# A decoder layer's expert tiles: products beside products on TensorE, and one weight copy moved to GpSimd

**Trace summary.** The page is one execution under the profiler, slowest core; times in us unless marked ns, Lnnn a source line. Parts: engine busy times, 40 slices in busy tenths (PEclk is TensorE's granted clock), DMA queues, the critical chain, the costliest instruction groups (busy, mean ns, idle before and its releaser), DMA issues. The chain is left out here.

```text
span 188.9 us, 4477 instructions
## 1 busy us (share of the span) xinstructions
PE 162.6 (86%) x1429; PEld 87.2 (46%) x1429; DVE 133.5 (71%) x523; ACT 104.7 (55%) x211; POOL 90.6 (48%) x186
## 2 busy tenths in 40 slices
PE   7899799999999999999998976998873879999960
PEld 2375376434344444444453344667753324444540
DVE  1775599888797979797564469788377749798620
ACT  3155757484857666666658342566543325576650
POOL 6283046544435343444355424487840478734342
PEclk9999999999999999999999999999985599999995
DMA  4997683504040413000000389111110033310000
GB/s 126 266 252 236 145 196 117 153 5 125 10 122 24 106 36 95 2 2 5 0 2 5 76 382 421 65 55 33 57 56 31 26 85 82 100 36 14 31 21 12
DMA packets 10835, 17.06 MB, mean 90 GB/s; under 512 B 1858, under 2 KB 8900, under 8 KB 10556
## 3 DMA queue, kind: packets, MB, share of 16 engines
q1 hardware_dynamic: 9596, 14.81, 25.9%
q0 software_dynamic: 800, 1.84, 3.3%
q10 hardware_dynamic: 416, 0.13, 0.3%
HBM read 12.97 MB, written 3.80 MB: 89 GB/s over the span
## 5 line engine op out<-in xcount | busy, mean ns | idle before, releaser
L740 DVE CUSTOM_DVE_ANT_0 scored<-ps,late_keys 128x512 bf16<-128x512 f32 (+3 forms) x128 | 56.5, 488 | 11.0 <-PE ps L1054 9.9
L440 ACT ACTIVATE probs<-ps 128x1024 f32<-128x1024 f32 (+3 forms) x64 | 41.9, 697 | 22.8 <-PE ps L1054 22.5
L615 POOL TENSOR_SCALAR_AFFINE_SELECT probs<-probs 128x256 f32<-128x256 f32 x64 | 25.9, 408 | 38.3 <-ACT probs L440 37.6
L1054 PE MATMUL ps<-ks,qs 72*128 72x512 bf16 (+3 forms) x128 | 33.6, 304 | 3.8 <-DVE mx L740 2.8
L1054 PE MATMUL ps<-qs,ks 74*128 74x512 bf16 (+3 forms) x128 | 26.9, 299 | 0.1
L1054 PE MATMUL ps<-probs,vg 128*32 128x512 f32 (+3 forms) x256 | 23.9, 445 | 0.3 <-POOL probs L615 0.2
L1054 PEld LDWEIGHTS ps<-ks,qs 72*128 72x128 bf16 x128 | 10.1, 97 | 22.0 <-DVE mx L740 17.2
L650 POOL DMA_INDIRECT probs<-rows_dram,token_at x10 | 11.5, 1149 | 10.9 <-DVE token_at L994 8.2
L656 POOL DMA_INDIRECT out<-probs,token_at x10 | 10.4, 1039 | 12.3 <-DVE probs L1014 11.3
L1033 DVE COPY ks<-qs 128x704 f32 x30 | 14.5, 538 | 1.2 <-DVE unit_expert L997 0.8
L1054 PEld LDWEIGHTS ps<-qs,ks 74*128 74x128 bf16 x128 | 11.8, 98 | 7.1 <-ACT probs L440 1.1
(11 more groups left out here) (185 smaller groups left out, 320.1 us busy)
## 6 DMA issues: line engine op xcount, KB each, us to landing
qs<-in_gate_up SPq DMA_DIRECT2D x1, 2816.0 KB, 9.3
qs<-q_parts_dram SPq DMA_DIRECT2D x21, 96.0 KB
ks<-k_parts_dram SPq DMA_DIRECT2D x21, 96.0 KB
ks<-in_down SPq DMA_DIRECT2D x1, 1536.0 KB, 12.6
k_parts_dram<-part SPq DMA_DIRECT2D x4, 256.0 KB, 2.7
rows_dram<-row SPq DMA_DIRECT2D x8, 128.0 KB
q_parts_dram<-part SPq DMA_DIRECT2D x6, 128.0 KB, 2.6
x_sb<-in_x SPq DMA_DIRECT2D x2, 256.0 KB, 4.7
```

The source lines that it names most:

```text
L440: nc.scalar.activation(probs[:, kt, 2 * pair:2 * pair + 2, kt * P:T], ps[:, bk:bk + 2, kt * P:T], ACT.Exp, scale=float(DH) ** -0.5).then_i ...
L615: nc.gpsimd.affine_select(out=blk, in_=blk, compare_op=ALU.is_ge, fill=0.0, base=0, pattern=[[0, 2], [1, P]], channel_multiplier=-1)\
L740: read = v.tensor_tensor_reduce(out=scored[:, u % 2, keys], in0=bank(S_BANK[u % 2])[:, keys], in1=late_keys[:, T - w:T], scale=1.0, scalar ...
L1054: return nc.tensor.matmul(o, lhs, rhs, start=start, stop=stop)
```

**Starting point.**

- median of three runs: 190.06 us
- the profiled execution's own time: 190.58 us
- its span in the trace: 188.9 us
- TensorE (PE) busy in the span: 162.6 us (86%)
- VectorE (DVE) busy: 133.5 us (71%)
- ScalarE (ACT) busy: 104.7 us (55%)
- GpSimd (POOL) busy: 90.6 us (48%)
- 156 to 180 us of the span, PE / DVE / ACT / POOL busy: 23.6 / 19.1 / 15.4 / 13.1 us
- granted TensorE clock from 152 to 184 us: 1.00

**Computes.**

```python
router_logits = jnp.einsum('sbh,eh->sbe', hidden_states, router_w)
routing_indices = jnp.argmax(router_logits, axis=-1)
for e in range(E):                      # E = 8, H = 128, I = 352
    mask = (routing_indices == e)[..., None]
    xe = jnp.where(mask, hidden_states, 0.0)
    g = jnp.einsum('sbh,ih->sbi', xe, gate_w[e])
    u = jnp.einsum('sbh,ih->sbi', xe, up_w[e])
    ye = jnp.einsum('sbi,hi->sbh', jax.nn.silu(g) * u, down_w[e])
    out = out + jnp.where(mask, ye, 0.0)
...
x = x + _L0_ffn_ref(_layernorm(x, axis=-1), ...)
```

**Modification.** Of the loop of the expert tiles, the order on every engine changes. TensorE now runs, per turn, `mx_b` of tile n, `mx_d` of n-2, `mx_a` of n+1 and `mx_c` of n-1; the registers that hold offsets are loaded between `mx_b` and `mx_d`. ScalarE and VectorE follow that order, and VectorE forms the hidden values between its first and second weight copy. The fourth down strip is copied by GpSimd, whose gathers, after the first three, are issued two at a time between copies and stores. `DIRECT = 1` only names what was so before.

```diff
@@ -541,12 +542,16 @@
             act.wait_ge(s["experts_known"], 2)
             copy_down(0)
             copy_down(1)
-            for step in range(NS + 4):
-                for fn, lag in ((mx_a, 0), (mx_b, 1), (mx_c, 2)):
-                    if 0 <= step - lag < NS:
-                        fn(step - lag)
-                if 2 <= step - 2 < NS:
-                    copy_down(step - 2)
+            mx_a(0)
+            for n in range(NS + 1):
+                if n < NS:
+                    mx_b(n)
+                if n + 1 < NS:
+                    mx_a(n + 1)
+                if n >= 1:
+                    mx_c(n - 1)
+                if 2 <= n < NS:
+                    copy_down(n)
 
         @block.gpsimd
         def _(pool):
@@ -646,18 +651,41 @@
 
             pool.wait_ge(s["rows_out"], 16 * (NT + 1))
             pool.wait_ge(s["token_at_ready"], 1)
-            for n in range(NS):
+            def gather(n):
                 nc.gpsimd.indirect_dma_start(routed[:, n, :], None, rows_dram,
                                              bass.IndirectOffsetOnAxis(ap=token_at[:, n:n + 1], axis=0))\
                     .then_inc(s[f"routed_in{n}"], 16)
 
-            for n in range(NS):
+            def copy_last_down(n):
+
+                if n >= 2:
+                    pool.wait_ge(s["y_mm"], n - 1)
+                j = STRIPS - 1
+                off = pool.value_load(unit_expert[0:1, 1, STRIPS * n + j:STRIPS * n + j + 1],
+                                      min_val=0, max_val=(E - 1) * IC * D)
+                nc.gpsimd.tensor_copy(down_unit[:, n % 2, j - 1, :], down_sb[:, bass.ds(off, IC * D)])\
+                    .then_inc(s["last_down_copied"], 1)
+
+            def send(n):
                 pool.wait_ge(s["y_ready"], n + 1)
                 nc.gpsimd.indirect_dma_start(
                     out.rearrange("b t d -> (b t) d"),
                     bass.IndirectOffsetOnAxis(ap=token_at[:, n:n + 1], axis=0),
                     y_sb[:, n % YB, :], None, bounds_check=NT * P - 1, oob_is_err=False)\
                     .then_inc(s[f"out_done{n % YB}"], 16)
+
+            for n in range(3):
+                gather(n)
+            pool.wait_ge(s["experts_in"], 32)
+            pool.wait_ge(s["experts_known"], 2)
+            for n in range(NS + 2):
+                if n < NS:
+                    copy_last_down(n)
+                if n >= 2:
+                    send(n - 2)
+                for k in (2 * n + 3, 2 * n + 4):
+                    if k < NS:
+                        gather(k)
             for k in range(YB):
                 pool.wait_ge(s[f"out_done{k}"], 16 * len(range(k, NS, YB)))
 
@@ -1014,39 +1042,28 @@
                 v.tensor_tensor(y_sb[:, n % YB, :], bank(6 + n % 2)[:, 0:D], routed[:, n, D:2 * D], ALU.add)\
                     .then_inc(s["y_ready"], 1)
 
-            def copy_last_down(n):
-
-                if n >= 2:
-                    dve.wait_ge(s["y_mm"], n - 1)
-                j = STRIPS - 1
-                off = dve.value_load(unit_expert[0:1, 1, STRIPS * n + j:STRIPS * n + j + 1],
-                                     min_val=0, max_val=(E - 1) * IC * D)
-                v.tensor_copy(down_unit[:, n % 2, j - 1, :], down_sb[:, bass.ds(off, IC * D)])\
-                    .then_inc(s["last_down_copied"], 1)
-
             def copy_gate_up(n):
 
                 if n >= 2:
                     dve.wait_ge(s["up_mm"], n - 1)
-                offs = tile_offsets(dve, 0, n, (E - 1) * 2 * I)
-                for j, off in list(enumerate(offs))[1:]:
-                    v.tensor_copy(gate_up_unit[:, n % 2, j - 1, :], gate_up_sb[:, bass.ds(off, 2 * I)])\
+                offs = tile_offsets(dve, 0, n, (E - 1) * 2 * I, lo=DIRECT)
+                for j, off in enumerate(offs):
+                    if j == 1 and n >= 2:
+                        mx_b(n - 2)
+                    v.tensor_copy(gate_up_unit[:, n % 2, j, :], gate_up_sb[:, bass.ds(off, 2 * I)])\
                         .then_inc(s["gate_up_copied"], 1)
 
             dve.wait_ge(s["experts_in"], 32)
             dve.wait_ge(s["experts_known"], 2)
             for n in range(2):
                 copy_gate_up(n)
-                copy_last_down(n)
-            for step in range(NS + 3):
-                if step - 1 < NS and step >= 1:
-                    mx_b(step - 1)
-                if 2 <= step + 1 < NS:
-                    copy_gate_up(step + 1)
-                if 0 <= step - 3 < NS:
-                    mx_d(step - 3)
-                    if step - 1 < NS:
-                        copy_last_down(step - 1)
+            for n in range(NS + 2):
+                if n + 2 < NS:
+                    copy_gate_up(n + 2)
+                elif n < NS:
+                    mx_b(n)
+                if n >= 2:
+                    mx_d(n - 2)
 
         @block.tensor
         def _(pe):
@@ -1398,12 +1415,16 @@
 
             pe.wait_ge(s["experts_in"], 32)
             pe.wait_ge(s["experts_known"], 2)
-            first_gate_up = {}
+            direct_gate_up, direct_down = {}, {}
 
             def find_gate_up(n):
 
-                first_gate_up[n] = pe.value_load(unit_expert[0:1, 0, STRIPS * n:STRIPS * n + 1],
-                                                 min_val=0, max_val=(E - 1) * 2 * I)
+                direct_gate_up[n] = tile_offsets(pe, 0, n, (E - 1) * 2 * I, hi=DIRECT)
+
+            def find_down(n):
+
+                direct_down[n] = pe.value_load(unit_expert[0:1, 1, STRIPS * n:STRIPS * n + 1],
+                                               min_val=0, max_val=(E - 1) * IC * D)
 
             find_gate_up(0)
 
@@ -1418,17 +1439,20 @@
             def mx_b(n):
 
 
-                off = first_gate_up[n]
+                offs = direct_gate_up[n]
                 pe.wait_ge(s["routed_t_ready"], n + 1)
-                pe.wait_ge(s["gate_up_copied"], (STRIPS - 1) * (n + 1))
+                pe.wait_ge(s["gate_up_copied"], (STRIPS - DIRECT) * (n + 1))
                 for start, base, name, free in ((0, 1, "gate_mm", "silu_done"), (I, 3, "up_mm", "hidden_ready")):
                     if n >= 2:
                         pe.wait_ge(s[free], n - 1)
-                    mm(bank(base + n % 2)[0:RR, 0:I], routed_t[:, n % 2, 0:RR], gate_up_sb[:, bass.ds(off + start, I)])
-                    for j in range(1, STRIPS):
+                    for j, off in enumerate(offs):
+                        strip = slice(RR * j, RR * (j + 1))
+                        mm(bank(base + n % 2)[strip, 0:I], routed_t[:, n % 2, strip],
+                           gate_up_sb[:, bass.ds(off + start, I)])
+                    for j in range(DIRECT, STRIPS):
                         strip = slice(RR * j, RR * (j + 1))
                         last = mm(bank(base + n % 2)[strip, 0:I], routed_t[:, n % 2, strip],
-                                  gate_up_unit[:, n % 2, j - 1, start:start + I])
+                                  gate_up_unit[:, n % 2, j - DIRECT, start:start + I])
                     last.then_inc(s[name], 1)
 
             def mx_c(n):
@@ -1441,8 +1465,7 @@
                     .then_inc(s["hidden_tr"], 1)
 
             def mx_d(n):
-                off = pe.value_load(unit_expert[0:1, 1, STRIPS * n:STRIPS * n + 1],
-                                    min_val=0, max_val=(E - 1) * IC * D)
+                off = direct_down[n]
                 pe.wait_ge(s["hidden_t_ready"], n + 1)
                 pe.wait_ge(s["down_copied"], (STRIPS - 2) * (n + 1))
                 pe.wait_ge(s["last_down_copied"], n + 1)
@@ -1458,12 +1481,20 @@
                                   down_unit[0:rows, n % 2, j - 1, c * D:(c + 1) * D], **ends)
                 last.then_inc(s["y_mm"], 1)
 
-            for step in range(NS + 3):
-                if 1 <= step < NS:
-                    find_gate_up(step)
-                for fn, lag in ((mx_a, 0), (mx_b, 1), (mx_c, 2), (mx_d, 3)):
-                    if 0 <= step - lag < NS:
-                        fn(step - lag)
+            mx_a(0)
+            for n in range(NS + 2):
+                if n < NS:
+                    mx_b(n)
+                if n + 1 < NS:
+                    find_gate_up(n + 1)
+                if 1 <= n <= NS:
+                    find_down(n - 1)
+                if n >= 2:
+                    mx_d(n - 2)
+                if n + 1 < NS:
+                    mx_a(n + 1)
+                if 1 <= n <= NS:
+                    mx_c(n - 1)
 
 
 # ---- launch: one core; the host only lays data out ----
```

More of the change, by code:

```diff
@@ L56 @@
 STRIPS = P // RR
+DIRECT = 1
 NU = (NT * P + E * (RR - 1)) // RR
@@ L147, in decoder_layer @@
         n = E * IC * D
-        gate_up_unit = ks[:].rearrange("p h t -> p (h t)").bitcast(F32)[:, n:n + 2 * (STRIPS - 1) * 2 * I]\
-            .rearrange("p (n j w) -> p n j w", n=2, j=STRIPS - 1)
+        gate_up_unit = ks[:].rearrange("p h t -> p (h t)").bitcast(F32)[:, n:n + 2 * (STRIPS - DIRECT) * 2 * I]\
```

(7 more changed lines are left out.)

**Estimate beforehand.** The prediction took the last stage to be bound by TensorE, nearly always busy there. Gains of 0.8 and 1.1 us, less 0.3 and 1.2, gave 0.4 us off: 189.6 us, range 188.0 to 191.2.

**Outcome.** The edit cost 1.0% of the run time.

The changed kernel takes 192.32 us (median of 20 runs) against 190.44 us for the kernel before (20 runs beside it): a ratio of 1.0101, with a 95% interval of 1.0079 to 1.0122. It is slower by 1.9 us, about 1%, and the interval lies clear of 1. The profiled execution took 192.97 us, its span is 191.2 us.

A forecast was written before the change was run, and what follows sets the result against it.

The forecast's parts named there:

- the gain of 0.8 us over the steady tiles: Last stage on TensorE: two turns a tile instead of four, likely gain 0.1 us a tile, about 0.8 us over eight tiles.
- early start: Start of the last stage: first strips start before the second gather lands; TensorE keeps about 1.1 of 1.27 us.
- The wait for the fresh copy: Steady tiles: strips need the tile's fresh transposed copy, with only three transposes to hide its 0.28 us and signals.
- A turn: TensorE's switch between 32-column strips and full transposes, taken to cost about 0.29 us (0.41 against 0.12 us).
- The tail: End of the stage: last two hidden tiles stand in a chain with their own down products, giving back 0.3 us.
- GpSimd's copy: Fourth down strip on GpSimd: about 0.6 us a copy, the fourth done after 18 us; TensorE waits 1.2 us in all.
- The way to the other side: GpSimd's copies contend with VectorE's for memory; fourth and fifth come 2 us or more late: 190.9 us. Chance of slower: 0.32.

**Why the prediction was wrong.**

The forecast was 0.4 us faster, 189.6 us with a range of 188.0 to 191.2; the kernel became 1.9 us slower, 192.3 us. The main cause is the new order on TensorE: with that order alone, and GpSimd as before, the kernel took 192.12 us, a ratio of 1.0076, which is three quarters of the loss. The term that failed is the gain of 0.8 us over the steady tiles, and the kept early start beside it: the five tiles between the fourth and the ninth gate product took 15.53 us instead of 14.77. Two things in the order cost the time, each shown by undoing it.

- **The loads of offsets were left out of the sum.** The prediction spoke of turns and copies and had no term for where TensorE's registers are loaded. A load takes the sequencer 0.3 us. The change puts two in a row between up and down products, and the gap there is 0.45 to 0.74 us where 0.29 would do. With one of them moved behind the down products, GpSimd as before, the gap was 0.29 to 0.30 us in all tiles and the ratio fell from 1.0076 to 0.9984, about 1.7 us. The loads and what follows them in the queue, not the strips, decided when the down products began: in one tile the second load ended at 164.67 us of the span, its register work, a range check, two semaphore waits and address work took the queue to 165.36, and the first down pass came at 165.42. From the third tile on one more semaphore wait stands there than in the first two, and the gap is 0.55 us instead of 0.45. What lies above that, up to 0.16 us with GpSimd as before, are steps of the queue that took longer in one tile than in another; why is open.
- **The wait for the fresh copy was named, and then priced too low.** The prediction said that the gate products now need a transposed copy for which only three transposes make room, and still kept 0.1 us a tile of gain. In the steady tiles the gap ahead of the gate pass was 0.40 us, and in the first two tiles there was nothing to hide the copy at all: 0.87 and 0.78 us from the transpose to the gate pass. Transposing the rows two tiles ahead, with GpSimd as before, brought that gap to 0.20 us and took 1.3 us off (192.12 to 190.81 us); in the steady tiles somewhat more than half of it came from these gaps, the rest from the ones ahead of the down products, which fell as well, to 0.42 to 0.48 us. The two repairs overlap in part: alone they take 0.0074 and 0.0092 off the ratio, together 0.0143, to 0.9933.
- **A turn was priced too high, and the fewer turns do pay.** The prediction took a turn between strips and full transposes as 0.29 us, from a gap of 0.41 us between the last down pass and the next transpose. That gap was the longest of six; the others are 0.32 or 0.33 us, and the last step of the queue, behind a load of an offset, came 0.1 us before the transpose. In the changed kernel, where no load stands there, the gap is 0.22 us against 0.11 between two down passes, so the turn itself is about 0.1 us. Up to down products, side by side, cost no turn at all. The steady period of before, 2.95 us (14.77 over five tiles), fell to 2.57 us once both waits were gone, and that kernel took 189.00 us against 190.25 beside it. That is more than the 0.1 us a tile forecast, though about 0.1 us of it comes from the load ahead of the transposes: the change writes it in a shorter form, without register work and a range check behind it. The Trainium skill (TensorEngine Tiling (Array Packing), Key Properties) says that a change of the tiling mode drains TensorE; by that rule, the traces agree: from up passes to transposes it is 0.41 us, from up passes to down passes 0.29.
- **The early start was counted as 1.1 us of gain and brought 0.2 to 0.6, which the next tiles lost again.** The step was that the first strips no longer wait for the second tile's rows and that TensorE keeps most of the 1.27 us. The wait did go: from the end of the first copy to the first gate pass it is 0.14 us. But that copy came 1.0 us later in the profile, since its transpose stood behind dummy passes at a granted clock of 0.50, which the change isn't shown to have caused; from the start of the first gather's issue to the first gate pass it is 4.78 us instead of 4.99. In the three other kernels that don't wait for the second tile's rows it is 4.37 to 4.52, and in the three others that do wait 4.85 to 5.19, so the gain is roughly 0.2 to 0.6 us. And then the second tile waited for its own copy and the third for VectorE's weight copies: from the first gate product to the fourth it took 7.45 us against 6.57. The order of before had the transposes of the first two tiles in time that was free anyway, and the new one brings the second into the loop. Between the last two gate products there now stand transposes of rows where before there were none: 3.19 us against 2.48, and 2.77 with the load moved and GpSimd as before.
- **The tail**, the last two tiles' hidden values and down products in one chain, was to give back 0.3 us; from the last gate product to the last pass it is 0.17 us longer.
- **GpSimd's copy was sized rightly, its waits too high.** A copy took 0.61 us against 0.6 forecast, and the fourth ended 19.5 us after the first gather began, against 18. The prediction put 1.2 us of waits in all at the copies of the fourth strips. TensorE was itself late by then: its queue reached the wait for the fourth copy 0.07 us after that had ended, and only in the fifth tile did the copy hold it, by 0.2 us. The gaps ahead of these tiles' down products are 0.70 and 0.74 us, where the other later tiles show 0.59 to 0.71. GpSimd's part alone, in the old order, made a ratio of 1.0039 (1.0006 to 1.0071), the orders alone 1.0076, both 1.0101. GpSimd's lateness showed in full when TensorE was made quicker: in the changed kernel with one load moved behind the down products, these two tiles' down products came 1.14 and 0.91 us after the last up pass, and the ratio, 1.0095, hardly moved; with GpSimd as before the same edit gave 0.9984.
- **The way to the other side** was seen in the wrong place: the prediction had GpSimd's copies contend with VectorE's and come late, which would end at 190.9 us, and most of the loss came from TensorE's own order and queue.

**What to carry to other kernels.**

When products are reordered, the register loads, waits and address work between them move too: look up where each load stands and what follows it in the queue, and put it behind a stream long enough to hide both, not two in a row where products wait. A pipeline stage that is brought closer to its consumer needs its copy's whole latency covered, in the first tiles as well, where nothing else runs; keep the lag and merge the turns apart from it. And try an order and a move of work between engines separately: here each cost something, and one hid part of the other.

**What the runs showed of the hardware.**

- A register load from SBUF is not in any busy time, and takes 0.3 us of TensorE's sequencer, 0.285 us of GpSimd's and 0.31 of ScalarE's, with one offset to fetch on the first two and four on the last. The Trainium skill (DMA: Bandwidth & Descriptors, Latency and other measured facts) gives about 600 ns as the floor of a `tensor_load`; the loads here, from SBUF, are half as long, and the measurement decides.
- VectorE is the odd one: its load of four offsets took 340 to 344 ns before, that of three offsets that begin at the second took 742 to 744 ns after. In the steady tiles VectorE had the time; in the third tile, whose gate products waited for its copies, all 0.74 us stood in the chain, where before the load ran beneath other work. Its load of one offset took 0.31 us in the kernel before. What makes it long wasn't tried.
- VectorE's 128x704 copies took 538 ns before, 621 ns in the changed kernel and 526 ns with the orders alone, so GpSimd's part slows them: in the changed kernel the eleven that ran beside a copy of GpSimd's took 771 ns in the mean, the other nineteen 535. The Trainium skill (SBUF — State Buffer, SBUF: two separate sides) has VectorE and GpSimd share a port pair, and that for some kinds of their instructions the one that starts first holds it to its end; the longer copies agree with that. It mattered little here: from the first gate product to the end of the copies that the third tile waits for it was 4.32 us in the changed kernel and 4.16 with the orders alone, and 3.74 with GpSimd's part alone against 3.44 before.
